# Attention rewritten around f16 parts packed in the contraction, with an fp32 weighing, in a fused cross-attention and mixture-of-experts kernel

## The chip, the cores and the metric

One Trainium2 chip, one of its cores. The time is the device time of one execution in microseconds. The kernel before took 952.19 us, the median of 3 runs (952.13 to 961.56).

## What is computed

A cross-attention block and then a mixture-of-experts block, both with a layer norm ahead and a residual around them. `x` is (4, 1024, 256), the context (4, 154, 256), 16 heads of 16.

```python
q = (layernorm(x) @ Wq.T + bq)         # 4 x 1024 queries, 16 heads of 16
k = (ctx @ Wk.T + bk); v = (ctx @ Wv.T + bv)   # 154 keys in a batch
scores = einsum('bhqd,bhkd->bhqk', q, k) / sqrt(16)
out = einsum('bhqk,bhkd->bhqd', softmax(scores), v)
x = x + out @ Wo.T + bo
n2 = layernorm(x)
probs = softmax(n2 @ router_w + router_b); top_w, top_idx = top_k(probs, 2)
for e in range(8):
    h = gelu(n2 @ expert_up[e].T)      # 1024 wide
    output += comb[:, e:e+1] * (h @ expert_down[e].T)
return x + output
```

## The kernel before, in words

Every engine has a program of its own, written out by hand, and they meet only at semaphores; there is no scheduler, so the order in each program is the order of the work. There are three stages.

**Setup.** Keys are made in fp32 and stored as `KB` (L1030 on ScalarE, L1300 on VectorE): for each head a copy of its 154 keys whose other heads' rows are zero, so that a contraction over 128 rows gives one head. Values are split into three bf16 parts (`vp`, L1311 to L1320), and matmuls with a 0/1 matrix bring them into chunks of 128 (head, key) columns (`pick_values`, L671; copied out by L1046 and L1323).

**Attention** runs over 32 tiles of 128 queries in 16 pairs. The loop is by ticks, one for each tile (`tick`, in the program of each engine), and a tick works at three tiles at once: the scores of tile n, the weighing of tile n-1, and what follows attention for tile n-2. Its steps:
- `scores` (L699): six fp32 matmuls, 128 queries as the loaded operand, `KB` as the moving one, 462 or 308 columns, into three PSUM banks in turn.
- `take_max` (L1128, VectorE): the maximum of each head (a minimum, as the scores are negated). `expo` (L950, ScalarE): 16 exponentials of 128x154, each with its head's maximum as bias, into `SX`.
- `turn_probs` (L712): 20 fp32 transposes of 128x128 put (head, key) on partitions. `take_hi` (L960, ScalarE) and `take_lo` (L1137, VectorE) make two f16 parts of each 512 columns.
- `weigh` (L729): 20 chunks of 5 matmuls (three bf16 parts of the values, two f16 parts of the probabilities, five of the six products), the probabilities as loaded operand, 34 columns moving, summed in the PSUM bank `O`. The sum of the probabilities comes out as a 17th column of each head.
- `normalise` (L1142, L1146), `turn_attn` (L738), `take_atT` (L965), `project_out` (L745), `add_residual` (L1153), the second layer norm (L1157, L1160, `rstd2` on GpSimd L529 and L531, `ln2_apply` L1167), `turn_n2` (L753), `logits` (L760: router weights of 8 columns as loaded operand), `turn_logits` (L765).
- Once a pair: the first layer norm of the next pair, `turn_x` (L680), `project_q` (L689), `take_q` (L932, L933).
- Once a batch of 8 tiles: routing, some 24 small dependent VectorE steps (`route`), `count_experts` on TensorE, and `scatter` on GpSimd: 16 indirect DMAs (L539), four of them in each of four half-pair steps.
- Beside this the weights of the first 4 experts (`EARLY`) are turned into two f16 parts in 32 pieces of 512 columns (`take_piece`: three GpSimd operations, L553, L554, L556).

**Between**: the last batch's routing and scatter (16 indirect DMAs on GpSimd), while the other 4 experts are split in 8 halves of 1 MB (`first_part` L1024 on ScalarE, `second_part` L1215 on VectorE). **Experts**: 71 blocks of 128 rows, each gathered, turned, multiplied with its expert's weights in f16 parts (L881, L895) and added to the output.

Two lines on which steps below rest: the weighing's products, and the loaded operand of the logits.

```python
for n, (probs, part) in enumerate(((hi, 0), (hi, 1), (hi, 2), (lo, 0), (lo, 1))):   # L726
last = mm(PJ[0:E, 0:2 * P], wr_sb[:, c, :], n2T[:, c, :], ...)                      # L760
```

## Time and profile before

| | us |
|---|---|
| median of 3 runs | 952.19 |
| the profiled execution's own time | 955.27 |
| its span, first to last instruction | 953.4 |
| setup, to the first score maximum | 42.1 |
| attention, to the 32nd tile's last exponential | 42.1 to 471 |
| last tiles, routing, scatter, expert weights | 471 to 545 |
| experts | 545 to 953.4 |

"Busy" is the time in which an engine has at least one instruction in flight; matmuls are pipelined, so a matmul's own duration (its mean) is longer than the distance to the next one. An fp32 matmul stands as two records. "Granted clock" is 1.00 when TensorE runs at 2.4 GHz and 0.50 at 1.2 GHz. Where a matmul row says 128*8, only 8 columns of the array are used (8*128: 8 rows).

### The profile page before, as it was taken

The numbers are of one execution on the slowest core, as the hardware profiler recorded it, in microseconds if no ns is written. First come the engines' busy times: TensorE is split into PE (matmuls) and PEld (weight loads), VectorE is DVE, ScalarE is ACT, GpSimd is POOL, SyncE is SP. The second block draws the span as 40 slices with busy tenths as digits, with TensorE's granted clock in tenths as the row PEclk, the third lists the DMA queues.
The fourth block names the chain that finished last, engine by engine and source line by source line (L and its number), as shares of the span: only waits on it lengthen the run. The fifth ranks groups of instructions, "written<-read, shape, count | busy, mean of one in ns | idle before, by whom it ended". The sixth has DMA issues, their size and how long they took to land.

```text
span 953.4 us, 25994 instructions
## 1 busy us (share of the span) xinstructions
PE 825.2 (87%) x7630; PEld 591.7 (62%) x7631; DVE 546.3 (57%) x1295; ACT 533.7 (56%) x1243; POOL 470.3 (49%) x601
## 2 busy tenths in 40 slices
PE   6799999988988889988930199999999999999995
PEld 4577777666766667766710056666676666666663
DVE  5677777767758677787657144444444444444441
ACT  4587777666766667756633154554554454554551
POOL 1013343455523665427648535565565566655542
PEclk9899999989999999999965599999999999999998
DMA  4012222122221333211246179988889898899994
GB/s 148 23 51 63 67 75 75 46 64 48 76 67 46 63 58 92 58 46 49 58 163 220 29 113 145 143 140 137 131 153 143 143 142 144 139 142 141 154 130 54
DMA packets 205489, 94.81 MB, mean 99 GB/s; under 512 B 169024, under 2 KB 197568, under 8 KB 204384
## 3 DMA queue, kind: packets, MB, share of 16 engines
q1 hardware_dynamic: 189648, 75.71, 39.0%
q0 software_dynamic: 15760, 18.05, 13.0%
q8 instruction: 48, 0.79, 0.4%
q14 instruction: 33, 0.27, 0.1%
HBM read 37.28 MB, written 18.03 MB: 58 GB/s over the span
## 4 chain that ended last, share of the span: by engine, by line
PE 36%; DMA 8%; POOL 4%; issue 3%; DVE 2%; ACT 1%; SPq 0%; POOLq 0%; DVEq 0%; ACTq 0%
PE banks L881 16%; PE banks L895 15%; DMA out_dram<-lo,ids 5%; POOL list_dram L539 3%; DMA out_dram<-hi,ids 2%; PE banks L869 1%; PE banks L699 1%; POOL gate L515 1%; PE banks L729 1%; PE banks L745 1%; DVE n L1167 1%; PE banks L712 1%; DMA list_dram<-ent,pos 0%; DMA lst<-list_dram 0%; ACT hi L960 0%
## 5 line engine op out<-in xcount | busy, mean ns | idle before, releaser
L881 PE MATMUL banks<-W,lo 128*128 x852 | 197.7, 382 | 5.4 <-issue 3.8
L950 ACT ACTIVATE SX<-banks,mx 128x154 f32<-128x154 f32 x512 | 163.8, 392 | 68.7 <-DVE mx L1128 68.4
L895 PE MATMUL banks<-W,SX 128*128 x1704 | 197.8, 273 | 1.4 <-DVE lo L1406 1.3
L1399 DVE SCALAR_TENSOR_TENSOR vp<-SX,vp 128x512 f16<-128x512 f32 x142 | 98.5, 693 | 165.9 <-ACT vp L1081 163.9
L895 PEld LDWEIGHTS banks<-W,SX 128*128 128x128 f16 x1704 | 166.3, 98 | 36.7 <-issue 3.0
L699 PE MATMUL banks<-W 128*128 (+2 forms) x384 | 173.7, 543 | 5.0 <-issue 3.2
L515 POOL TENSOR_TENSOR gate<-gate 128x1 f32<-128x1 f32 x158 | 81.8, 518 | 145.7 <-DMA out_dram<-lo,ids 43.5
L881 PEld LDWEIGHTS banks<-W,lo 128*128 128x128 f16 x852 | 83.8, 98 | 93.7 <-issue 11.4
L1137 DVE TENSOR_TENSOR lo<-banks,hi 128x512 f16<-128x512 f32 x160 | 109.8, 687 | 41.8 <-ACT hi L960 40.9
L1128 DVE TENSOR_REDUCE mx<-banks 128x3 f32<-128x462 f32 (+1 forms) x192 | 110.6, 576 | 40.0 <-PE banks L699 37.6
L960 ACT ACTIVATE hi<-banks 128x512 f16<-128x512 f32 x160 | 96.0, 601 | 53.0 <-PE banks L712 50.2
L1077 ACT ACTIVATE SX<-banks 128x512 f32<-128x512 f32 x142 | 84.8, 597 | 72.0 <-PE banks L881 69.2
L712 PEld LDWEIGHTS banks<-cst,SX 128*128 128x128 f32 x640 | 80.8, 143 | 55.7 <-issue 44.3
L729 PE MATMUL banks<-vp,hi 128*128 128x34 bf16 (+1 forms) x1920 | 97.3, 178 | 20.2 <-DVE attn L1146 20.2
L729 PEld LDWEIGHTS banks<-vp,hi 128*128 128x128 f16 x1920 | 94.4, 96 | 26.7 <-issue 24.3
L614 POOL DMA_INDIRECT out_dram<-lo,ids x54 | 86.6, 1604 | 32.9 <-issue 30.6
L1069 ACT ACTIVATE lo<-banks 128x256 f16<-128x256 f32 x71 | 27.2, 384 | 130.4 <-PE banks L869 128.8
L712 PE MATMUL banks<-cst,SX 128*128 128x128 f32 x640 | 97.5, 276 | 2.0 <-DVE lo L1137 2.0
L1081 ACT ACTIVATE vp<-SX 128x512 f16<-128x512 f32 x142 | 89.4, 629 | 6.2
L729 PE MATMUL banks<-vp,lo 128*128 128x34 bf16 (+1 forms) x1280 | 92.7, 177 | 0.0
L539 POOL DMA_INDIRECT list_dram<-ent,pos x64 | 71.8, 1122 | 17.1 <-issue 16.7
L604 POOL DMA_INDIRECT hi<-n_dram,idg x71 | 73.5, 1035 | 11.2 <-issue 9.9
(133 smaller groups left out, 1011.6 us busy)
## 6 DMA issues: line engine op xcount, KB each, us to landing
W<-experts_dram SPq DMA_DIRECT2D x32, 256.0 KB
SX<-experts_dram SPq DMA_DIRECT2D x6, 1024.0 KB, 6.5
xt<-x_dram SPq DMA_DIRECT2D x16, 256.0 KB
xr<-x_dram SPq DMA_DIRECT2D x32, 128.0 KB, 2.8
out_dram<-x SPq DMA_DIRECT2D x32, 128.0 KB
n_dram<-n SPq DMA_DIRECT2D x32, 128.0 KB
SX<-vp SPq DMA_TRANSPOSE x142
vp<-experts_dram SPq DMA_DIRECT2D x2, 1024.0 KB, 8.6
```

What stands on the lines that cost most here:

```text
L515: nc.gpsimd.tensor_tensor(gate[:, 1:2], gate[:, 0:1], gate[:, 0:1], ALU.add).then_inc(gate_step, 1)
L539: pool.indirect_dma_start(out=list_dram, out_offset=bass.IndirectOffsetOnAxis(ap=pos[:, k, t:t + 1], axis=0), in_=ent[:, t, k, :], in_offs ...
L699: mm(SC[g % SLOTS][:, 0:w * SK], qT[:, c, par, :], KB[:, bass.ds((p // BATCH_PAIRS) * COLS + (c * HALF + h * SK), w * SK)], start=True, st ...
L712: last = nc.tensor.transpose(PT[(par + j) % 2][:, c * P:(c + 1) * P], SX[:, par, (4 * j + c) * P:(4 * j + c + 1) * P], ident)
L729: last = mm(O[:, h0 * VH:h0 * VH + w], probs[:, c * P:(c + 1) * P], Vcur[:, at:at + w], start=c == 0 and n == 0, stop=c == CHUNKS - 1 and ...
L881: last = mm(UP[par][u], xgT[:, par, xa, c, :], W16[:, bass.ds(v + (at + wa * PIECE), PIECE)], start=c == 0 and n == 0, stop=c == DC - 1 an ...
L895: last = mm(Y[:, 0:D], hT[slot][:, k // 4, ha, k % 4], W16[:, bass.ds(v + (at + wa * PIECE), D)], start=k == 0 and n == 0, stop=k == F // ...
L950: last = A(SX[:, par, head * SK:(head + 1) * SK], SC[g % SLOTS][:, h * SK:(h + 1) * SK], ACT.Exp, bias=mx[:, head:head + 1], scale=-1.0)
L960: A(hi[:, j * 4 * P:(j + 1) * 4 * P], PT[(par + j) % 2], ACT.Copy).then_inc(hi_done, 1)
L1128: V.tensor_reduce(mx[:, h:h + w], SC[g % SLOTS][:, 0:w * SK].rearrange("p (h k) -> p h k", k=SK), AX.X, ALU.min).then_inc(s_max, 1)
L1137: V.tensor_tensor(lo[:, at], PT[(par + j) % 2], hi[:, at], ALU.subtract).then_inc(pt_empty, 1)
L1399: V.scalar_tensor_tensor(hN[slot][:, u, 1], hh[:, par, u * 512:(u + 1) * 512], H_SCALE, hN[slot][:, u, 0], ALU.mult, ALU.subtract).then_in ...
```

## The change

**Scores.** Queries and keys are split into f16 parts. A duo of heads (`DUOS` = 8) takes 96 rows of the contraction: 32 rows of queries' first part, 32 of their second part, 32 of the first part again, against the keys' first, first and second parts. `KP` holds the keys so packed, made in the setup by `keys(j)` on three engines; `QP` holds the queries, put in place by `pack`, 12 SBUF-to-SBUF DMAs a pair on the SP queue. The scores are taken twice. First `scores`: 8 f16 matmuls of 308 columns, only for the maxima (`take_max`, 8 of 308 columns, into two banks). Then `split_max` makes two f16 parts of the 16 maxima, `turn_max` turns them, and `place_max` (ScalarE) writes them to rows 96 to 127 of `QP`, so that `shifted_scores` gives scores less their maximum, keys on partitions and queries on the free axis, in 20 chunks of 128 (every fifth chunk is two matmuls of 64 output rows).

**Exponentials** are then 5 of 128x512 without bias. The 20 transposes, `take_hi` and `take_lo` are gone.

**Weighing** is fp32: 24 matmuls, values (`Vt`, 34 columns: two heads of 17) as the loaded operand, 128 columns of `SX` moving. The output lies on PSUM partitions 0 to 33 or 64 to 97 (`SIDE` = 64), alternately. It comes out with heads on partitions, so `take_weighed` (ScalarE) and `turn_weighed` (4 fp32 transposes) are added before `normalise`.

**Logits** take the tokens as loaded operand; `turn_logits`, its copy and `take_lg` go, `take_logits` adds the bias on VectorE. **Expert weights**: 6 experts (48 pieces, one and a half a tick) in the attention stage, the first part by ScalarE (`first_piece`), two GpSimd operations (`second_piece`) instead of three; 2 experts (4 halves) after it. **Scatter**: one tile's two indirect DMAs a tick. **Loops** are written out. **Values** in the setup: 15 fp32 matmuls a batch, of which five have one row in the contraction (the bias).

```diff
-EARLY = 4
+EARLY = 6
+SLOTS = 4
+UNITS = 8
...
-            def turn_probs(k, par, j):
...
-            def weigh(k, par, pair, j):
...
+            def scores(n, j):
...
+                if DUOS * n + j > 1:
+                    pe.wait_ge(s_max, DUOS * n + j - 1)
+                mm(SC[j % 2][:, 0:DUO], QP[p % 2][0:PACK, j, par * P:(par + 1) * P], KP[0:PACK, n // BATCH_TILES, j, :],
+                   start=True, stop=True).then_inc(s_full, 1)
...
+                mm(MT[0:2 * H, 0:P], mh[:], ident16[:], start=True, stop=True).then_inc(m_full, 1)
...
+            def shifted_scores(k, g):
...
+                if g == 0:
+                    pe.wait_ge(m_rows, k + 1)
+                if turn > 1:
+                    pe.wait_ge(exp_done, turn - 1)
                 for c in range(4):
...
+                    for quad, s, _, key, n, row in chunk(4 * g + c):
+                        last = mm(ST[turn % 2][row:row + n, c * P:(c + 1) * P], KP[:, k // BATCH_TILES, 2 * quad + s, key:key + n],
+                                  QP[p % 2][:, 2 * quad + s, par * P:(par + 1) * P], start=True, stop=True)
+                last.then_inc(st_full, 1)
...
+            def weigh(k, g):
...
+                for i in range(4 * g, 4 * g + 4):
+                    for quad, s, kind, _, _, _ in chunk(i):
+                        last = mm(O[s * SIDE:s * SIDE + 2 * VH, quad * P:(quad + 1) * P],
+                                  Vt[:, k // BATCH_TILES, quad, s, kind].rearrange("p s v -> p (s v)"), SX[:, k % 2, i * P:(i + 1) * P],
+                                  start=quad == 0 and kind == 0, stop=quad == QUADS - 1 and kind == KINDS - 1, skip_group_check=True)
                 last.then_inc(pv_done, 1)
...
+            def turn_weighed(m):
...
+                pe.wait_ge(o_taken, m + 1)
+                for quad in range(QUADS):
+                    last = nc.tensor.transpose(O[:, quad * P:(quad + 1) * P], OS[:, quad * P:(quad + 1) * P], ident)
+                last.then_inc(o_turned, 1)
```

TensorE's order in a tick:

```diff
+                shifted_scores(k, 0)
+                scores(n, 0)
+                shifted_scores(k, 1)
+                scores(n, 1)
+                turn_weighed(m)
+                if more:
+                    turn_x(p + 1)
+                scores(n, 2)
+                scores(n, 3)
+                weigh(k, 0)
+                shifted_scores(k, 2)
+                scores(n, 4)
+                turn_attn(m)
+                if par == 0 and (p, "count") in PJ_USE:
+                    count_experts((p - 2) // BATCH_PAIRS - 1)
+                if more:
+                    project_q(p + 1, 0)
+                scores(n, 5)
+                weigh(k, 1)
+                scores(n, 6)
+                if more:
+                    project_q(p + 1, 1)
+                shifted_scores(k, 3)
+                scores(n, 7)
+                weigh(k, 2)
+                shifted_scores(k, 4)
+                weigh(k, 3)
+                turn_max(n)
+                if late:
+                    turn_n2(p - 2)
+                project_out(m)
+                weigh(k, 4)
+                if late:
+                    logits(p - 2)
```

ScalarE's (`more` and `late` are even ticks), VectorE's and GpSimd's:

```diff
+                take_weighed(m)
+                expo(k, 0)
+                expo(k, 1)
...
+                if more:
+                    take_xnT(p + 1)
+                expo(k, 2)
+                take_atT(m)
+                if more:
+                    take_q(p + 1)
+                expo(k, 3)
+                expo(k, 4)
+                place_max(n)
+                if par == 0 and pair_there(p - 2):
+                    take_n2T(p - 2)
+                for i in pieces_of(n):
+                    first_piece(i)
...
+                normalise(m)
+                take_max(n, 0)
+                take_max(n, 1)
+                if par == 1 and pair_there(p - 2):
+                    take_logits(p - 2)
+                ln2_apply(n - 3)
...
+                take_max(n, 2)
+                if coming:
+                    ln1_stats(p + 2, 0)
+                take_max(n, 3)
...
+                take_max(n, 4)
+                if coming:
+                    ln1_aggr(p + 2)
+                take_max(n, 5)
...
+                take_max(n, 6)
+                if more:
+                    take_q_rest(p + 1)
+                take_max(n, 7)
+                split_max(n)
+                if coming:
+                    ln1_apply(p + 2)
+                add_residual(m)
...
+                if tile_there(n - 3):
+                    rstd2(n - 3)
+                if tile_there(n - 2):
+                    residual(n - 2)
+                routed, t = divmod(n - 13, BATCH_TILES)
...
+                if par == 1 and pair_there(p + 2):
+                    rstd1(p + 2)
+                for i in pieces_of(n):
+                    second_piece(i)
```

## Rows read from the trace of the kernel before

**Rows 1.** The page's 40 slices of the span: busy tenths, granted clock

```profile
PE   6799999988988889988930199999999999999995
PEclk9899999989999999999965599999999999999998
```

**Rows 2.** Busy time by stretch: us, each engine busy (instructions), clock, DMA share, GB/s

```profile
94.50:172.00 77.50, 74.46 (x897) 56.30 (x896) 57.48 (x130) 55.71 (x161) 30.62 (x43) 1.00 0.23 68
...
545.00:953.40 408.40, 390.96 (x2696) 266.01 (x2696) 171.22 (x421) 201.06 (x355) 222.90 (x277) 0.98 0.88 135
```

**Rows 3.** The same of the maxima's tile alone: six VectorE reductions to a tile of queries

```profile
42.10:94.50 52.40, 17.20 (x30) 25.33 (x80) 1.00 0.20 62
94.50:172.00 77.50, 20.76 (x36) 30.77 (x97) 1.00 0.23 68
172.00:289.10 117.10, 27.66 (x48) 41.00 (x128) 0.96 0.23 60
```

**Rows 4.** TensorE groups in 94.5 to 172: count, busy us, mean ns, idle before

```profile
L699 PE MATMUL banks<-W 128*128 x73 | 32.7, 535 | 0.0
L712 PE MATMUL banks<-cst,SX 128*128 128x128 f32 x122 | 18.4, 273 | 0.0
L729 PE MATMUL banks<-vp,hi 128*128 128x34 bf16 x360 | 18.2, 177 | 3.0 <-DVE attn L1146 3.0
L745 PE MATMUL banks<-wo_sb,atT 128*128 128x256 f32 x24 | 6.2, 379 | 0.0
```

**Rows 5.** ScalarE, VectorE and GpSimd groups in 94.5 to 172

```profile
L950 ACT ACTIVATE SX<-banks,mx 128x154 f32<-128x154 f32 x97 | 31.1, 391 | 9.0 <-DVE mx L1128 9.0
L1128 DVE TENSOR_REDUCE mx<-banks 128x3 f32<-128x462 f32 (+1 forms) x36 | 20.8, 577 | 6.2 <-PE banks L699 5.8
L1137 DVE TENSOR_TENSOR lo<-banks,hi 128x512 f16<-128x512 f32 x30 | 20.6, 687 | 8.4 <-ACT hi L960 8.4
L960 ACT ACTIVATE hi<-banks 128x512 f16<-128x512 f32 x30 | 18.0, 601 | 8.9 <-PE banks L712 8.4
L556 POOL TENSOR_TENSOR W<-W 128x512 f32 x6 | 6.9, 1153 | 1.1 <-POOL W L554 1.1
L553 POOL TENSOR_TENSOR W<-W,w_scale 128x512 f32<-128x512 f32 x6 | 6.2, 1036 | 0.0
```

**Rows 6.** Timeline of TensorE and its loads: start us, length us, line, count

```profile
256.78 0.77 PE L699 MATMUL banks<-W 128*128 x2
257.56 1.03 PE L760 MATMUL banks<-n2T,wr_sb 128*8 128x256 f32 x4
...
259.40 0.60 PE L712 MATMUL banks<-cst,SX 128*128 128x128 f32 x4
...
257.56 0.53 PEld L760 LDWEIGHTS banks<-n2T,wr_sb 128*8 128x8 f32 x4 [0.50 <-DVE x L1153]
258.52 0.30 PEld L699 LDWEIGHTS banks<-W 128*128 128x128 f32 x2 [0.43 <-issue]
...
281.57 0.94 PE L699 MATMUL banks<-W 128*128 x2
...
281.97 0.14 PEld L712 LDWEIGHTS banks<-cst,SX 128*128 128x128 f32 x1 [0.20 <-issue]
```

**Rows 7.** Timeline of the setup, ScalarE and TensorE

```profile
12.83 6.16 ACT L1030 ACTIVATE W<-banks,bkm,cst 128x616 f32<-128x616 f32 x8
...
21.38 3.62 PE L652 MATMUL banks<-W,SX 128*128 128x256 f32 x16
...
41.07 2.31 PE L699 MATMUL banks<-W 128*128 128x462 f32 x6 [0.86 <-ACT W L1046]
```

**Rows 8.** Groups in 499 to 533; last, the scatters in 100 to 400

```profile
L539 POOL DMA_INDIRECT list_dram<-ent,pos x16 | 24.6, 1539 | 4.3 <-issue 3.8 <-POOL gate L515 0.5
L1215 DVE SCALAR_TENSOR_TENSOR W<-SX,W 128x2048 f16<-128x2048 f32 x6 | 13.6, 2297 | 3.0 <-ACT W L1024 2.9
...
L539 POOL DMA_INDIRECT list_dram<-ent,pos x32 | 31.5, 984 | 8.6 <-issue 8.6
```

More of the change, by code:

```diff
@@ L723, in weigh @@
                     pe.wait_ge(attn_done, k)
-                for c in range(4 * j, 4 * j + 4):
-                    h0 = P * c // SK
-                    w = VH if h0 == H - 1 else 2 * VH
-                    for n, (probs, part) in enumerate(((hi, 0), (hi, 1), (hi, 2), (lo, 0), (lo, 1))):
-                        at = c * VCOLS + part * 2 * VH
-                        last = mm(O[:, h0 * VH:h0 * VH + w], probs[:, c * P:(c + 1) * P],
-                                  Vcur[:, at:at + w], start=c == 0 and n == 0,
-                                  stop=c == CHUNKS - 1 and n == 4, skip_group_check=True)
@@ L816, in body @@
-            def body(p, b, counts=False):
-                if pair_there(p):
-                    pe.wait_ge(pj_empty, pj_first(p, b, counts) - (1 if p is not 0 else 0))
-                tick(p, 0, b, counts)
-                if pair_there(p):
-                    pe.wait_ge(q_ready, p + 1)
-                tick(p, 1, b)
-            pe.wait_ge(wv_in, 32)
-            values(0)
-            values(1)
+                more = par == 0 and pair_there(p + 1)
+                late = par == 0 and pair_there(p - 2)
@@ L851, in _ @@
-            for p in range(LAST_BODY, PAIRS + 2):
-                body(p, (p - 2) // BATCH_PAIRS, counts=p == LAST_BODY + 1)
-            count_experts(B - 1, pj_use(PAIRS + 2, B, "count"))
-            pe.wait_ge(pj_empty, pj_use(PAIRS + 2, B, "count") + 1)
+            project_q(0, 1)
+            for j in range(4, DUOS):
+                keys(j)
+            pe.wait_ge(wv_in, 32)
+            pe.wait_ge(init_done, 5)
+            for f in range(2):
+                mm(O[:, f * D:(f + 1) * D], one_row[:], bv_row[:], start=True, stop=True)
@@ L944, in expo, with take_weighed, place_max @@
+            def take_weighed(m):
+                if not tile_there(m):
+                    return
+                act.wait_ge(pv_done, TURNS * (m + 1))
+                if m > 0:
+                    act.wait_ge(o_turned, m)
+                A(OS[:], O, ACT.Copy).then_inc(o_taken, 1)
+            def place_max(n):
                 if not tile_there(n):
                     return
[L946 to L951 removed]
@@ L952, in expo @@
[L952 to L964 removed]
+                p, par = divmod(n, 2)
@@ L1119, in ln1_apply, with take_q_rest @@
                 last.then_inc(ln1_step, 1)
-            def take_max(n, g):
+            def take_q_rest(p):
+                dve.wait_ge(q_hi, p + 1)
+                if p > 0:
+                    dve.wait_ge(packed[(p - 1) % 2], 16 * 12 * ((p - 1) // 2 + 1))
+                for f in range(DC):
+                    last = V.scalar_tensor_tensor(ql[:, f, :], PJ[:, f * 2 * P:(f + 1) * 2 * P], bq_sb[:, f:f + 1], qh[:, f, :],
+                                                  ALU.add, ALU.subtract)
+                last.then_inc(pj_empty, 1)
@@ L1335, in _ @@
-            for p in range(LAST_BODY, PAIRS + 2):
-                body(p, (p - 2) // BATCH_PAIRS, routes=p in (LAST_BODY, PAIRS + 1), counts=p == LAST_BODY + 1)
-            route(B - 1, 4, count=pj_use(PAIRS + 2, B, "count"))
-            for u in range(3):
+            ln1_apply(0)
+            dve.wait_ge(set_step, 4)
+            for j in range(4):
+                keys(j)
+            dve.wait_ge(wq_in, 32)
+            take_q_rest(0)
+            for j in range(4, DUOS):
+                keys(j)
@@ L1340, in _ @@
+            ln1_stats(1, 0)
+            ln1_stats(1, 1)
+            ln1_aggr(1)
+            ln1_apply(1)
+            dve.wait_ge(wts_in, 64)
+            for n in range(TICKS + 2):
+                tick(n)
+            route(B - 1, 4, count=PJ_USE[PAIRS + 2, "count"])
+            for u in range(2):
                 second_part(u)
```

1018 lines of the change are left out of this document (446 added, 572 removed).

## The prediction

> **What bounds the kernel now.** I read the slices of the page first, then stretches, then groups, then the timeline at the places that the change touches. [rows 1] show two plateaus of a busy TensorE with a hole between them in which its clock is at half. The second plateau, the experts, is 408 us at 391 busy [rows 2] and the change leaves it alone. In the attention plateau TensorE is busy 74.46 of 77.50 us while VectorE has 57.48 and ScalarE 55.71 [rows 2]: TensorE is the bound, the others have a quarter of slack. [rows 3] give the pace, six maxima to a tile: 36 in 77.5 us is 12.9 us a tick without routing, 48 in 117.1 is 14.6 with it. All 32 tiles take 429 us (42.1 to 471). So what counts is the length of a tick on TensorE, and how often it stands still in it.
>
> **TensorE's work in a tick.** From [rows 4]: scores 32.7/6 = 5.4 us busy, 20 transposes 18.4/6 = 3.1, weighing about 3 to 5 with its two parts interleaved; the change takes all of it away. What it puts there I price by distances in [rows 6]: four fp32 records of 256 columns take 1.03 us at a mean of 0.38, so (1.03-0.38)/3 = 0.217 us each, or two cycles a column at 2.4 GHz; four transposes of 128 columns take 0.60 at 0.273, so 0.109 each.
> - Maxima's scores: 8 of 308 f16 columns, one cycle a column: 8 x 0.13 = 1.05 us.
> - Shifted scores: 24 f16 matmuls of 128 columns. No such form is in the trace; the ends are 0.025 us (an f16 load with 34 columns, as in L729) and 0.109 (fp32). I take half of 0.109: 1.2 us.
> - Fp32 weighing: 24 matmuls, two records of 0.109 each: 5.2 us if they stand in line. The outputs lie alternately on lower and upper PSUM partitions, so two neighbours use different halves of the array and could run together: then 24 x 0.109 plus a tail for each of the five groups, 3.2 us. No row shows two halves at work. I take 3.2 and keep 5.2 for the range.
> - Turning the weighed tile 0.43, the maxima 0.06. What stays (turning x, the attention and n2, two projections, logits) comes to 2.8 us a tick by the same distances.
>
> Sum 8.7 us. But narrow operands cost a stop. In [rows 6] L760, with 8 columns of the array, follows L699 and its weights load at 257.56, when the last L699 matmul has ended (256.78+0.77), and L699's weights after it load at 258.52 behind 0.43 us of idle loads. Between two full-width lines this isn't so: L712's weights load at 281.97 while L699 runs to 282.51. By distances it is 0.18 us lost going in and 0.20 coming out. The rows can't say whether width or something else of L760 does it, though the wait shown there, VectorE's, was long over. The new tick goes from full width to half or quarter width and back 17 times (weighing five times, the half-width fifth chunks of the shifted scores four times, the turned maxima): 17 x 0.19 = 3.2 us. Bounds: nothing, and 17 x 0.43 = 7.3. I take 3.2: 11.9 us of work and stops, against 12.4 busy before [rows 2].
>
> The Trainium skill bears on both. "TensorEngine Tiling (Array Packing)", Key Properties, says that a change of tiling mode drains TensorE, and that is what the loads in [rows 6] look like. The same section and "TensorE: Matmul & The Clock Gate", Measured speedup vs the span model, say that column tiles run side by side (3 of them 2.38 times as fast). By the first rule alone the tick is 13.9 us of work, by both 11.9.
>
> **The waits of a tick.** The new order makes one chain through all engines. It runs from `place_max` of one tick (copying 32x1024 on ScalarE: 0.601 us for 512 columns against 0.39 for 154 [rows 5] gives 0.6 ns a column, 0.9 to 1.1 us; call its end zero) to the next:
> - ScalarE, even tick: two pieces and `take_weighed` at 0.6 us each, done at 1.8. TensorE turns to 2.5, `normalise` ends at 3.4, two maxima (0.36 apart) free the banks, `scores` 2 and 3 go at 3.9 and 4.3. TensorE stood still some 1.4 us.
> - VectorE's next is `ln2_apply`, which waits for `rstd2`, queued on GpSimd behind two `second_piece`. One operation there is 1.04 to 1.15 us [rows 5]; the scaling one may be cheaper with one input. So the pieces end between 4.1 and 5.2, `rstd2` about 0.85 later, `ln2_apply` (0.9) between 5.9 and 7.0. Behind it wait `take_max` 2 to 7. TensorE, through `weigh` 0 and shifted group 2 at 6.1, loses 0 to 1.0 us for `scores` 4.
> - From `scores` 4 TensorE has 6.3 us in a row: attention turn 0.2, q 1.74, three scores 0.4, weighing groups 1 to 3 with stops 2.7, shifted groups 3 and 4 with stops 1.0, the stop for the maxima 0.2. ScalarE's `take_q`, VectorE's `take_q_rest` (0.84), the last maximum and `split_max` end beside it. Then 0.25 and `place_max`. An even tick is 13.9 to 14.7; I take 13.9, the cheap scaling.
> - Odd tick: TensorE is still at n2, the projection, weighing 4 and the logits for 2.2 us, so it comes late to the turning (3.3); the maxima then go behind `normalise`, `take_logits`, `ln2_apply`, and `scores` 5 goes at 7.6. Then 4.2 us of TensorE and 1.3 to `place_max`: 13.2.
>
> Mean 13.6 us against 12.9 without routing. Routing costs before: 14.6-12.9 = 1.7 us a tick over 8 ticks [rows 3], 26 us in all over the stage (429 less 30 x 12.9 and 16 for the first two). After, scattering is one tile a tick (3 us of GpSimd between `residual` and the pieces, which fit while GpSimd waits for `first_piece`), and the VectorE steps are part hidden: 3 us a batch, 9 in all. Attention: 6 + 10.5 for the first two ticks, 30 x 13.6 = 408, 9: 433.5 against 429, so **+4**.
>
> ScalarE's and VectorE's savings are real (16 exponentials 31.1/6 = 5.2 us become 5 x 0.6; `take_hi` 3.0 and `take_lo` 3.4 go [rows 5]) but they are hidden: they shorten no step of the chain above. `pack` is 12 DMAs a pair on the SP queue; it has more than a tick from `take_q_rest` to the next pair's first scores, so I cost it nothing, and if SP fell behind, TensorE would wait at `scores` 0.
>
> **Setup.** Before, the first scores are at 41.07 [rows 7]. After: keys are 8 duos of 8 records, 8 x 2.1 = 16.4 us of TensorE, half clock at first, from about 10 us; with turning and q they end near 31. VectorE and ScalarE keep step (616 columns are 0.77 us [rows 7]). Values are 4 batches of 30 records (about 2.6 us at 0.109 or less; before, 16 records of 256 took 3.62 [rows 7]), and each of the five bias matmuls has one row, so up to 10 stops of 0.19: 3.6 to 5.5 a batch. First scores at 46 to 54; I take 50, **+9**.
>
> **Between.** GpSimd's 16 scatters end the stretch: 24.6 us at a mean of 1.54, where 32 in the attention stage have 0.98 [rows 8]. Eight halves of 2.3 us on VectorE lie beside them; four go: half of the 16 x 0.56 = 9 us, -5, and four more gate operations +1: **-4**. Last tiles as before. Experts 0.
>
> Sum: +4 +9 -4 = +9 on the profiled execution's 955.27, so 964. That execution lies 3 us above the median of the runs, so the forecast in the metric is 961.
>
> **Rivals.**
> - *Halves of the array don't run side by side* (slower). The weighing takes 5.2 and not 3.2 us; 0.44 a group, five groups, 31 ticks: +68, less what the waits take up, so 1010 to 1029. For it: no row shows an overlap, and every row of the weighing now is full width. Against it: the kernel alternates the halves. It decides once weighing takes over 4 us a tick.
> - *Narrow operands cost little, the chain is looser* (faster). Were the stop of L760 something of its own, 3.2 us a tick go; then ScalarE's and VectorE's chain stays, about 12.2 us a tick: 31 x 1.4 = 43 less, 918. For it: two narrow forms only, each once a pair. Against it: the same 0.2 us before and after.
> - *The chain is longer* (slower): GpSimd's scaling costs 1.04 like L553, and 1.5 to 2.5 us of waiting at the start of each tick lets the clock fall at times. It was 0.96 to 1.00 in the stage [rows 3], with waits of 1 us for `attn` [rows 4]. Tick 14.7: +33, 995.
> - *Most hidden after all*: TensorE's 11.9 of work with waits of 0.3: 30 x 1.4 = 42 less, joined with the second rival.
>
> **How the numbers follow.** Forecast 0.40 (own range 940 to 985), side by side fails 0.20, looser or hidden 0.28, longer chain 0.12. A measurement of this kernel tells about 1% from no change, so "faster" is under 942.7 and "slower" over 961.7. Faster: 0.27 and 0.09 of the forecast's own range, 0.36. Same: 0.18 (0.01 from the looser case). Slower: 0.46. Range 905 to 1030.
>
> **What would show it.** A tick (8 maxima) of 13.2 to 13.9 us. Weighing rows of two records 0.1 us apart for different halves, else the first rival. Loads after a change of width beginning at the end of the last matmul, else the second. TensorE idle before `turn_weighed` and `scores` 2; VectorE idle before `ln2_apply` on GpSimd, else the pieces are cheap. First scores near 50. ScalarE and VectorE busy under 60% in attention. The forecast is wrong if the tick is under 12.5 or over 14.5.

## The result, and the profile after

The changed kernel takes 1036.85 us (median of four executions, 1030.36 to 1047.81) against 955.92 us (four, 952.13 to 961.56): ratio 1.082, 95% interval 1.071 to 1.093. It is slower, by 81 us, where 961 was forecast; 1036.85 lies just outside the range of 905 to 1030. The profiled execution is the longest of the four: 1047.81 us with a span of 1046.0, 92.6 us over the span before. It is a slow one beside the other three (1030.4 to 1040.7), and the half clock of its setup, described under e4, is 11 us by itself, so not all of the 92.6 us belongs to the 81 between the medians.

Where the 92.6 us are, by stretch. First the page's 40 slices, TensorE's busy tenths and its granted clock, which answer to [rows 1].

```profile
PE   5988887977888888887985107999999999999996
...
PEclk9758888888798978979768557999999999999999
```

Before, the clock's digits in the first plateau were 8 and 9, and nearly all 9. Now 7 and 8 prevail: TensorE loses its full clock again and again. By stretch (us, busy time of TensorE, its loads, VectorE, ScalarE, GpSimd, then clock, DMA share, GB/s), to be read beside [rows 2]:

```profile
0.00:63.00 63.00, 50.35 (x200) 33.30 (x201) 25.53 (x51) 13.12 (x30) 17.18 (x27) 0.80 0.20 56
...
131.00:257.00 126.00, 103.52 (x827) 68.95 (x827) 67.63 (x206) 52.12 (x93) 45.79 (x56) 0.84 0.24 72
...
640.00:1046.00 406.00, 386.52 (x2677) 263.15 (x2675) 169.93 (x418) 197.33 (x350) 219.97 (x274) 0.99 0.88 135
```

- Setup: the first maximum starts at 63.7 us, before at 42.2: **+21.5** (forecast +9).
- Attention, from there to the end of the last tile's last exponential: 496.5 us (to 560.15) against 428.0 (to 470.20), **+68.5** (forecast +4). TensorE was busy 74.46 of 77.50 us [rows 2]; now it is busy 103.52 of 126, at a clock of 0.84 where it had 1.00.
- From there to the first expert products: 73.3 (to 633.43) against 75.2 (to 545.40), -1.9 (forecast -4). Experts 412.6 against 408.0, +4.6; the experts' code is the same, and executions of one kernel differ by more than that.

So nearly all of the loss is in the two places that the change rewrote. The pace in attention, taken from the maxima as in [rows 3] (eight reductions to a tick now; us, VectorE's busy time in them, TensorE's clock, DMA share, GB/s), an odd tick and an even one:

```profile
131.70:143.80 12.10, 3.69 (x8) 0.86 0.29 87
143.80:162.60 18.80, 3.61 (x8) 0.82 0.22 67
```

From first maximum to first maximum, odd ticks take 10.6 to 14.0 us and even ticks with pieces to split 17.9 to 19.7. The forecast's 13.2 and 13.9 were counted from the end of one `place_max` to the end of the next, which divides a pair at other points; the sum of a pair is the same by either count: 27.1 forecast, 30.8 here. The groups of two batches, 131 to 385 us, that answer to [rows 4] and [rows 5] (line, engine, operation, count, busy us, mean ns, idle before):

```profile
L688 PE MATMUL banks<-SX,W 128*34 128x128 f32 x768 | 73.9, 309 | 0.0
...
L652 PE MATMUL banks<-W,area 96*128 96x308 f16 x128 | 44.6, 349 | 40.8 <-DVE mx L1092 39.6
L676 PE MATMUL banks<-area,W 128*128 128x128 f16 x256 | 35.3, 231 | 0.0
...
L521 POOL TENSOR_SCALAR lo<-lo 128x512 f32<-128x512 f32 x12 | 17.9, 1495 | 64.1 <-ACT W L965 64.1
...
L523 POOL TENSOR_TENSOR W<-lo,W 128x512 f16<-128x512 f32 x13 | 15.1, 1158 | 1.1
```

TensorE's idle time is all in front of the maxima's score products (L652), 40.8 us that VectorE's maxima end. GpSimd's scaling of a piece (L521) takes 1.50 us; in [rows 5] the same scaling, written as a product of two tensors, took 1.04. `place_max` (L942, in the timeline below) takes 1.01 us, as estimated. The waits of the same stretch (engine, line, what it waited for: us in all, times, longest) say who is behind VectorE:

```profile
PE banks L652 <- DVE mx L1092: 39.6, 28, 2.8
...
DVE mx L1092 <- PE banks L652: 31.5, 30, 1.9
...
DVE n L1138 <- POOL rs L505: 20.8, 8, 3.1
```

VectorE's `ln2_apply` (L1138) waits 8 times for GpSimd's `rstd2` (L505), once in each pair, up to 3.1 us. One even tick, in the timeline (start us, length us, engine, line), shows the chain from end to end:

```profile
139.73 1.01 ACT L942 ACTIVATE area<-banks 32x1024 f16<-32x1024 f32 x1 [0.21 <-PE banks L661]
...
143.85 0.85 DVE L1092 TENSOR_REDUCE mx<-banks 128x2 f32<-128x308 f32 x2
...
144.19 1.49 POOL L521 TENSOR_SCALAR hi<-hi 128x512 f32<-128x512 f32 x1
144.38 0.10 PEld L652 LDWEIGHTS banks<-W,area 96*128 96x128 f16 x1 [1.06 <-DVE mx L1092]
...
145.77 1.16 POOL L523 TENSOR_TENSOR W<-hi,W 128x512 f16<-128x512 f32 x1
...
147.15 0.57 POOL L505 TENSOR_TENSOR rs<-rs,half_pow 128x1 f32<-128x1 f32 x1
...
147.75 0.80 DVE L1138 TENSOR_SCALAR n<-x,mv,rs 128x256 f32<-128x256 f32 x1 [3.04 <-POOL rs L505]
148.48 1.48 DVE L1092 TENSOR_REDUCE mx<-banks 128x2 f32<-128x308 f32 x3
...
149.00 0.44 PE L652 MATMUL banks<-W,area 96*128 96x308 f16 x1 [2.81 <-DVE mx L1092]
...
149.66 1.92 PE L639 MATMUL banks<-xnT,wq_sb 128*128 128x256 f32 x4
...
153.42 1.05 PE L639 MATMUL banks<-xnT,wq_sb 128*128 128x256 f32 x4
...
157.38 1.01 ACT L942 ACTIVATE area<-banks 32x1024 f16<-32x1024 f32 x1 [0.46 <-PE banks L661]
...
170.60 1.01 ACT L942 ACTIVATE area<-banks 32x1024 f16<-32x1024 f32 x1 [0.21 <-PE banks L661]
```

Read it from the top: `place_max` of the tick before ends at 140.74 (L942); the second of two second pieces ends at 146.93 (L523), `rstd2` behind it at 147.72, `ln2_apply` runs to 148.55, the third maximum to 148.95, and score product 4 starts at 149.00, after 2.81 us in which TensorE did nothing. Then look at L639, one and the same four products: 1.92 us at 149.66 and 1.05 at 153.42. The granted clock is at half in between (the row has the columns of the stretches above):

```profile
146.70:153.40 6.70, 4.40 (x19) 3.00 (x20) 2.53 (x5) 0.51 (x2) 1.63 (x4) 0.50 0.12 44
```

It falls to 1.2 GHz at 146.6, 0.4 us into the long stop and some 2 us behind a shorter one (the 1.06 us ahead of 144.38), and is back at 2.4 GHz at 153.5, 4.5 us after the long stop. So the trace can't say which of the two stops makes it fall.

### The profile page after: what moved, and what is told of

It is laid out like the page before. It is cut to its first block and busy times, and to the rows that moved or that the text cites. A ratio compares the mean times of both kernels' runs of the same rounds, so it can differ in the third digit from the quotient of the medians.

```text
span 1046.0 us, 20965 instructions
## 1 busy us (share of the span) xinstructions
PE 864.6 (83%) x6218; PEld 577.1 (55%) x6219; DVE 477.2 (46%) x1301; ACT 433.7 (41%) x765; POOL 506.7 (48%) x627
## 5 line engine op out<-in xcount | busy, mean ns | idle before, releaser
L1361 DVE SCALAR_TENSOR_TENSOR area<-SX,area 128x512 f16<-128x512 f32 x142 | 98.7, 695 | 169.6 <-ACT area L1036 169.6
L927 ACT ACTIVATE SX<-banks 128x512 f32<-128x512 f32 x160 | 93.4, 597 | 159.6 <-PE banks L676 159.6
L1092 DVE TENSOR_REDUCE mx<-banks 128x2 f32<-128x308 f32 x256 | 115.9, 470 | 95.4 <-PE banks L652 93.3
L688 PE MATMUL banks<-SX,W 128*34 128x128 f32 x1536 | 151.0, 313 | 1.0 <-DVE attn L1114 1.0
L652 PE MATMUL banks<-W,area 96*128 96x308 f16 x256 | 90.7, 359 | 73.8 <-DVE mx L1092 71.8
L688 PEld LDWEIGHTS banks<-SX,W 128*34 128x34 f32 x1536 | 100.1, 126 | 43.4 <-issue 30.4
L1032 ACT ACTIVATE SX<-banks 128x512 f32<-128x512 f32 x142 | 84.9, 598 | 75.1 <-PE banks L846 72.2
L521 POOL TENSOR_SCALAR lo<-lo 128x512 f32<-128x512 f32 x24 | 35.9, 1496 | 119.2 <-ACT W L965 119.2
L676 PE MATMUL banks<-area,W 128*128 128x128 f16 (+1 forms) x768 | 92.3, 243 | 1.5 <-ACT area L942 1.5
L1036 ACT ACTIVATE area<-SX 128x512 f16<-128x512 f32 x142 | 89.4, 630 | 6.2
L521 POOL TENSOR_SCALAR hi<-hi 128x512 f32<-128x512 f32 x24 | 35.9, 1497 | 111.9 <-ACT W L965 111.9
L652 PEld LDWEIGHTS banks<-W,area 96*128 96x128 f16 x256 | 27.3, 107 | 104.3 <-DVE mx L1092 93.6
L676 PEld LDWEIGHTS banks<-area,W 128*128 128x128 f16 (+1 forms) x768 | 51.6, 106 | 48.8 <-issue 27.2
```

Source lines behind the costliest of these rows:

```text
L652: mm(SC[j % 2][:, 0:DUO], QP[p % 2][0:PACK, j, par * P:(par + 1) * P], KP[0:PACK, n // BATCH_TILES, j, :], start=True, stop=True).then_inc ...
L676: last = mm(ST[turn % 2][row:row + n, c * P:(c + 1) * P], KP[:, k // BATCH_TILES, 2 * quad + s, key:key + n], QP[p % 2][:, 2 * quad + s, p ...
L688: last = mm(O[s * SIDE:s * SIDE + 2 * VH, quad * P:(quad + 1) * P], Vt[:, k // BATCH_TILES, quad, s, kind].rearrange("p s v -> p (s v)"), ...
L927: A(SX[:, k % 2, g * 4 * P:(g + 1) * 4 * P], ST[turn % 2], ACT.Exp, scale=HD ** -0.5).then_inc(exp_done, 1)
L1036: A(hN[slot][:, u, 0], hh[:, par, of], ACT.Copy, scale=H_SCALE).then_inc(h_hi, 1)
L1092: V.tensor_reduce(mx[:, 2 * j:2 * j + 2], SC[j % 2][:, 0:DUO].rearrange("p (h k) -> p h k", k=SK), AX.X, ALU.max).then_inc(s_max, 1)
```

## The experiments

The theory from that reading, A: every even tick pays a stop behind GpSimd's second pieces, and pays again in granted clock. Rivals: B, TensorE's own work and its stops at changes of width set the tick, and waits only fill what they leave; C, for the setup, the one-row bias products. Times are medians (lowest to highest). The kernel before, run again beside each group of runs, had medians of 951.8 to 956.3, so groups can differ by 4 or 5 us. "First" and "last" are the starts of the first maximum of tile 0 and of tile 31 in the profiled execution.

| run | edit to the changed kernel | us | first | last |
|---|---|---|---|---|
| changed kernel | | 1036.9 (1030.4 to 1047.8) | 63.7 | 542.0 |
| e1_pool_tt | scaling of a piece with two tensors | 1028.1 (1019.4 to 1037.7) | 53.9 | 524.9 |
| e2_pieces_later | second pieces one tick later | 971.8 (963.8 to 975.6) | 51.8 | 469.8 |
| e3_warm | long stop filled | 1020.8 (1008.1 to 1027.8) | 64.8 | 521.0 |
| e4_bias_rows | bias product over 128 rows | 1025.6 (1019.3 to 1026.8) | 49.0 | 523.7 |
| e5_ln2_late | ln2_apply behind the maxima | 975.4 (972.6 to 977.7) | 53.6 | 474.8 |
| e6_later_norm | e2, and two maxima ahead of normalise | 938.0 (930.5 to 946.5) | 53.9 | 433.2 |
| e7_later_fill | e2, and short stop filled | 953.3 (943.6 to 966.4) | 54.0 | 446.8 |
| e9_norm_only | two maxima ahead of normalise | 1011.7 (1000.0 to 1015.5) | 63.2 | 517.3 |
| e10_warm_fill | both stops filled | 985.7 (980.9 to 996.5) | 52.0 | 486.2 |
| e11_later_norm_rows | e6 and e4 | 921.1 (915.5 to 926.5) | 47.2 | 421.7 |
| e12_all_four | e11 and e1 | 920.2 (918.0 to 920.9) | 49.4 | 428.8 |

**e1, the cheaper scaling alone.**

```diff
-                G.tensor_scalar(early_piece[i % SLOTS], early_piece[i % SLOTS], W_SCALE, None, ALU.mult).then_inc(piece_up, 1)
+                G.tensor_tensor(early_piece[i % SLOTS], early_piece[i % SLOTS], w_scale[:].broadcast_to([P, PIECE]), ALU.mult).then_inc(piece_up, 1)
```

> Edit: GpSimd's scaling of a piece is a TENSOR_TENSOR with a broadcast scale instead of a TENSOR_SCALAR; nothing else. The trace of the changed kernel has the TENSOR_SCALAR of 128x512 at 1.50 us, [rows 5] has a TENSOR_TENSOR of the same size with the broadcast scale at about 1.04. Theory A (in every even tick ln2_apply, and with it score product 4 and all behind it, waits for two second pieces and then rstd2 on GpSimd): the wait of 3.0 us before ln2_apply falls by 2 x 0.46 = 0.9 us in each even tick with pieces, about 14 of them, so 13 us off, and a little more if the clock falls for a shorter time: 1015 to 1026. Theory B (the tick is set by TensorE's own work and the stops at changes of width; the wait only fills what they leave): the time stays within 3 us of the changed kernel's 1037.

The stop before score product 4 fell from 2.81 to 1.84 us, just the 0.9 expected, and even ticks from 18.8 to 17.4. But odd ticks went from 12.0 to 13.3: the half-clock stretch is as long as before and now reaches into them. Attention from first to last is 471.0 us, in e4 (same order, TENSOR_SCALAR) 474.7. So the gain in the median, 9 us, is between the theories and within the scatter of both; this run alone decides nothing.

**e2, the second pieces out of the way of `rstd2`.**

```diff
-                for i in pieces_of(n):
+                for i in pieces_of(n - 1):
                     second_piece(i)
+            for i in pieces_of(TICKS + 1):
+                second_piece(i)
```

> Edit: GpSimd makes the second pieces of tick n in tick n+1, behind that tick's rstd2 and residual, so that rstd2 finds GpSimd free. Theory A: the waits of ln2_apply for rstd2 (20.8 us in 8 ticks between 131 and 385 us) all but vanish, even ticks fall from 18.8 us to the 13.2 of odd ones or 14.7 at most, TensorE's clock stays at its full level through a tick, and 14 to 15 ticks by 4.1 to 5.6 us is 57 to 84 us off: 953 to 980. Theory B (work and width changes set the tick): even ticks stay over 17 us, at most 15 us off. A third outcome, at 985 to 1015: the wait goes but the clock still falls in each pair, so that the stretch at half of it was not the wait's doing.

971.8: 65 us off, as A expects, by moving one loop on an engine that is half idle. `ln2_apply` no longer appears among the waits. Even ticks take 13.8 us where they took 18.8 (12.6 by the forecast's count, which had 13.9). B falls.

**e5, the same wait removed on VectorE's side.** GpSimd stays exactly as in the changed kernel.

```diff
                 take_max(n, 1)
...
-                ln2_apply(n - 3)
...
                 split_max(n)
+                ln2_apply(n - 3)
```

> Edit: VectorE does ln2_apply of tick n-3 behind the eighth maximum and the splitting of the maxima instead of between the second and the third; GpSimd's order and its TENSOR_SCALAR are those of the changed kernel. Theory A, from its other end: with nothing between the second and third maximum TensorE no longer waits in the middle of an even tick, while the second pieces still delay rstd2 as before. Even ticks fall from 18.8 us to 14 to 15 us: 60 us off or a little less, since turn_n2 at the end of the even tick may now wait up to 0.5 us for the normalised rows: 965 to 990. If GpSimd were late in another way (the pieces and not rstd2 are what the tick ends on, or the work and the width changes set it): 1020 to 1037.

975.4, the same as e2 within the scatter. The pieces are as late as ever; it matters only that the third to eighth maximum stand behind something that waits for them. That confirms the place of the wait from its other end.

**e3 and e10, the clock by itself.** The stops stay; TensorE does useless products in them.

```diff
                 shifted_scores(k, 2)
+                if par == 0 and 4 < n < TILES:
+                    for _ in range(6):
+                        mm(MT[:, 256:512], wq_sb[:, 0, 0:P], wq_sb[:, 0, :], start=True, stop=True)
                 scores(n, 4)
```

> Edit: in each even tick from 6 on TensorE gets six fp32 products of 128x256 (0.43 us each at the full clock, 2.6 us together) into free columns just before score product 4, that is into the 2.8 us in which it waits; the chain through GpSimd is as it was. Theory A with the clock as a cost of its own: the granted clock no longer falls to half behind the wait, the 6.8 us at half clock of a pair (where TensorE's work takes twice its time) shrink by 2.5 to 3.4 us, 14 pairs, so 35 to 48 us off: 989 to 1002. If the clock falls all the same or costs nothing: the time stays or grows by up to 10 us, 1037 to 1047. If the wait itself was no wait of the chain but TensorE's own lateness, 2.6 us more of work in each even tick shows in full: 1073.

1020.8: a gain, where more work with nothing else changed could only lose, but a third of what was expected. The clock was full in one stretch of 82 us from 138 on and fell again in each group of routed ticks and at the other, shorter stop. So e10 fills that one too (two such products ahead of `scores(n, 2)`, every tick):

> Edit: the changed kernel with its two stops per tick left as they are, and filled: six fp32 products of 128x256 ahead of score product 4 of each even tick, two ahead of score product 2 of every tick, all into free columns. It measures what the fallen clock costs by itself. Expected: TensorE's granted clock is full from the first even tick with pieces on to the end of attention, a pair takes 16.8 + 10.6 = 27.4 us (both lengths are in the run with the six products alone, in the ticks that had no fall) instead of 30.8 to 33.6, attention 438 us plus some 8 for the routed ticks instead of 478; 1000 to 1010. What is left over the run with the second pieces later and the same two products (953) is the price of the wait: 14 times 3.0 us, 42 us. If the clock were no cost of its own, 1037 or more.

985.7, 51 us under the changed kernel, with 78 + 62 products more to do. The same stretches as above, an even tick and an odd one, then the clock over two batches:

```profile
125.00:141.80 16.80, 3.61 (x8) 1.00 0.21 64
141.80:152.40 10.60, 3.63 (x8) 1.00 0.38 110
```

```profile
131.00:385.00 254.00, 238.97 (x2032) 167.81 (x2030) 147.03 (x453) 117.57 (x208) 126.91 (x155) 0.99 0.28 78
```

16.8 and 10.6 are as expected, the total is 14 to 24 us better: the setup of this execution was the quick one (first maximum at 52.0), and attention took 434.2 us from first to last against 478.3. The clock's price in attention is thus 44 us, or more if the added products cost anything. With the long stop alone filled (e3) attention took 456.2, so each of the two stops has about half of it, 22 us.

**e7, the long stop gone and the short one filled.**

> Edit: the second pieces one tick later, and besides two fp32 products of 128x256 into free columns ahead of score product 2 of each tick (0.43 us each at the full clock, 0.86 us together), in the stop of 0.83 to 1.27 us that is there. The stop itself stays. Theory A with the clock as a cost of its own: without an idle stretch the granted clock stays at its full level through attention; the stretches at half of it (3.4 to 6.8 us in each pair of 27.3 us) lose 1.5 to 3 us a pair, 15 pairs: 22 to 45 us off 972, 927 to 950, and odd and even ticks of 12.0 and 12.5 us. If such short stops don't move the clock: 972, or up to 10 us more.

953.3 over ten executions, 3 us above the expected band; the profiled one, 943.6, is the shortest. Its pairs take 24.4 us (10.6 and 13.8) at full clock:

```profile
131.00:385.00 254.00, 234.93 (x2124) 163.16 (x2124) 165.41 (x494) 128.45 (x228) 144.66 (x180) 1.00 0.35 88
```

Attention is 392.8 us, 41.4 under e10: that is the price of the wait for GpSimd at full clock, 14 ticks of 3.0. (By the medians the two runs are 32 us apart: this trace is e7's shortest execution.) Three ends of `place_max` in e7, ahead of an even tick, behind it and behind the odd one, give the ticks by the forecast's count, 12.6 and 11.8 us:

```profile
118.51 1.01 ACT L947 ACTIVATE area<-banks 32x1024 f16<-32x1024 f32 x1 [0.21 <-PE banks L663]
...
131.11 1.01 ACT L947 ACTIVATE area<-banks 32x1024 f16<-32x1024 f32 x1 [0.46 <-PE banks L663]
...
142.91 1.01 ACT L947 ACTIVATE area<-banks 32x1024 f16<-32x1024 f32 x1 [0.21 <-PE banks L663]
```

**e6, the short stop itself.** In e2 TensorE still stood for 1.27 us of each odd tick and 0.83 of each even one ahead of `scores(n, 2)`.

```diff
-                normalise(m)
                 take_max(n, 0)
                 take_max(n, 1)
+                normalise(m)
```

> Edit: the second pieces one tick later, as in the run before last of this kind (972), and besides VectorE takes the first two maxima of a tick ahead of the normalising of the weighed values, not behind it. In that run TensorE still idles 1.27 us (odd ticks, 0.83 in even ones) ahead of score product 2 of every tick, because VectorE's first maximum stands behind RECIPROCAL and attn, which wait for turn_weighed. Theory D (this second stop of each tick costs its length, and the half-clock stretches of 3.4 to 6.8 us a pair follow from it): 32 ticks by 0.7 us is 22 us, and clock given back makes it up to 45 us: 930 to 955. Rival: weigh(k, 0) now waits for the normalising in its place (it needs O free), nothing is gained: 965 to 975.

938.0, 34 us under e2 ("the run before last of this kind" is e2) and **faster than the kernel before**, by 2.7% (ratio 0.973, interval 0.964 to 0.982, so a gain of less than 2% isn't excluded). Two plain ticks, and TensorE at the start of one:

```profile
107.40:117.00 9.60, 3.76 (x8) 1.00 0.32 97
117.00:130.00 13.00, 3.71 (x8) 1.00 0.36 105
```

```profile
153.49 0.60 PE L654 MATMUL banks<-W,area 96*128 96x308 f16 x2
154.62 0.63 PE L690 MATMUL banks<-SX,W 128*34 128x128 f32 x8 [0.53 <-DVE attn L1116]
```

The rival was partly right: the weighing (L690) now waits for `attn`, but 0.27 or 0.53 us where 0.83 or 1.27 stood. The pair takes 22.6 us, 4.7 less than in e2: 1.8 us would be the stop (24.4 in e7 to 22.6 here), the rest is clock given back with nothing filled in (0.97 between 131 and 385 us, 0.89 in e2).

**e9, that edit without the other.**

> Edit: of the run that gave 938 only the second half, the first two maxima ahead of the normalising; the second pieces stay where the changed kernel has them. Theory A: rstd2 still comes behind two second pieces, which begin at ScalarE's first_piece at the end of the odd tick, so the even tick's stop ends no earlier and only the odd ticks get shorter (12.0 to 13.9 now, 9.6 to 12 then): 15 times 1.5 to 2.5 us off, 1000 to 1015. Rival (the order of maxima and normalising was the whole matter, the second pieces only happened to be there): 945 to 975, as much as both together.

1011.7, as A expects. Odd ticks fell to 10.5, and the long stop grew to 3.7 us: what is saved ahead of it is waited out in it, since GpSimd decides when it ends.

**e4, the one-row bias products of the setup.** `one_row` and `bv_row` become 128 rows high, with zeros below row 0 of the bias.

```diff
-                    last = mm(o, one_row[0:1, 0:n], bv_row[:].rearrange("p (h d) -> p h d", d=HD)[:, pick, :],
+                    last = mm(o, one_row[:, 0:n], bv_row[:].rearrange("p (h d) -> p h d", d=HD)[:, pick, :],
```

> Edit: the bias of the values is added by a product over all 128 rows (a ones tile and a tile that holds the bias in row 0 and zeros below) instead of one over a single row; the same number of products and columns. Theory C (in the setup the values take 7.3 us a batch instead of the 3.6 to 5.5 forecast because each of 20 one-row products stops TensorE twice and keeps the clock at half): a batch falls to 5 us or less and attention begins 9 to 12 us earlier, 1025 to 1028. Rival: the values' other cause, narrow fp32 products at half clock whatever the rows: attention begins within 2 us of 63.7 and the time stays.

Median 1025.6 and a first maximum at 49.0. But only part of that is the rows. Among the nine traced kernels that have the one-row form, the first maximum starts at 51.8 to 54.0 in six and at 63.2 to 64.8 in three, the changed kernel's own trace among them. One batch of values in that trace is from 41.09 to 48.43; the same batch in e2's, in the timeline (columns as above):

```profile
38.65 0.71 PE L621 MATMUL banks<-W,SX 128*128 128x128 f32 x4
39.29 0.48 PE L623 MATMUL banks<-bv_row,one_row 1*128 1x128 f32 x2
...
42.90 0.71 PE L621 MATMUL banks<-W,SX 128*128 128x128 f32 x4
```

and in the changed kernel's:

```profile
41.09 1.22 PE L619 MATMUL banks<-W,SX 128*128 128x128 f32 x4
42.24 0.79 PE L621 MATMUL banks<-bv_row,one_row 1*128 1x128 f32 x2
```

The batch takes 4.25 us (42.90 less 38.65) at full clock and 7.3 at half. In e4 the same batch takes 3.16 us. So the changes of rows cost the values 1.1 us a batch, 4.4 in all, and the half clock, when it comes, 11 us. It came in none of the three traces with 128-row bias products (first maxima at 49.0, 47.2 and 49.4) and in three of nine with one-row ones; that is too few to say the rows are its cause.

**e11 and e12, the edits together.**

> Edit: second pieces a tick later, the first two maxima ahead of the normalising (both as in the run at 938), and the bias of the values added by a product over 128 rows. Changes between 128 rows and 1 row cost 0.10 us each in the run of bare products, where such a sequence also ended with the clock at half; the setup has 40 of them. Expected: attention begins at 49 us (49.0 in the run with this edit alone) instead of 53.9, so 5 us off: 930 to 936. If the setup's gain is lost again in attention: 938.

> Edit: as the run with three edits, and GpSimd's scaling as TENSOR_TENSOR with the broadcast scale (1.04 instead of 1.50 us a piece). With the pieces no longer ahead of rstd2, the 0.46 us a piece lies in GpSimd's free time in plain ticks. Expected: no difference to the run with three edits beyond 4 us (at most the routed ticks, in which GpSimd also writes the lists, shorten): 926 to 936. If GpSimd still set the tick, 36 pieces by 0.46 us would show as 16 us: 916.

921.1 and 920.2 us, **3.3 and 3.2% faster than the kernel before** (0.9671, 0.9626 to 0.9717; 0.9678, 0.9642 to 0.9714). The scaling makes no difference once nothing waits for it. e11 lies 17 us under e6 by the medians, where 5 were expected. The traces place 11 of them: 6.7 us are the setup's (47.2 against 53.9), 4.8 attention's. The other 5 or so are no finding: the kernel before was itself 3.7 us quicker beside e11 (951.8) than beside e6 (955.5), and e6's five executions lie 16 us apart.

**e8, widths and rows by themselves.** This kernel computes nothing of the reference but copies x; TensorE runs bare products with nothing to wait for.

> This kernel copies x to its output and computes nothing else; TensorE runs sequences of 32 products of 128 columns of input each, with nothing to wait for, and between them 20 dense f16 products of 512. Output rows (the used columns of the array) and input rows are changed within a sequence. Expected by the prediction's term (0.19 us at each change of width): f16, all of full width: 0.055 us each, 1.8 us the sequence; f16, 128 and 64 columns in turn: 31 changes, 5.9 us more, 7.7 us; f16, 34 columns at 0 and at 64 in turn: no more than 1.8, less if the two halves run side by side; f16, 128 rows and 96 rows in turn: 1.8 if a change of rows is free, 7.7 if it stops as a width does; f16 128 rows and 1 row in turn: the same question for the bias of the values; fp32, full: 0.22 us each, 7 us; fp32, 34 columns always at 0: 7 us; fp32, 34 columns at 0 and 64 in turn: 3.5 us if side by side, 7 us if not; f16 and fp32 of full width in turn: 4.4 us if a change of type is free. If there is no such stop (rival: what the prediction read as a stop was loading and draining at a wait), the sequences in turn last as long as their products alone.

The timeline of four of the sequences (start, length of a record, line): f16 of 128 and 64 columns in turn; f16 of 34 columns at 0 and at 64; f16 of 128 rows and of 1; fp32 of 34 columns at 0 and at 64.

```profile
36.01 0.23 PE L60 MATMUL banks<-half 128*128 128x128 f16 x1
36.17 0.24 PE L61 MATMUL banks<-half 128*64 128x128 f16 x1
36.34 0.23 PE L60 MATMUL banks<-half 128*128 128x128 f16 x1
...
48.51 0.22 PE L64 MATMUL banks<-half 128*34 128x128 f16 x1
48.51 0.22 PE L65 MATMUL banks<-half 128*34 128x128 f16 x1
48.56 0.22 PE L64 MATMUL banks<-half 128*34 128x128 f16 x1
...
60.43 0.23 PE L73 MATMUL banks<-half 1*128 1x128 f16 x1
60.58 0.23 PE L72 MATMUL banks<-half 128*128 128x128 f16 x1
...
95.64 0.27 PE L84 MATMUL banks<-full 128*34 128x128 f32 x1
95.65 0.27 PE L85 MATMUL banks<-full 128*34 128x128 f32 x1
95.75 0.27 PE L84 MATMUL banks<-full 128*34 128x128 f32 x1
```

Read the starts, not the lengths. All of one width: a product every 0.056 us. Widths in turn: 0.168 a product at full clock, so a change costs 0.11, not 0.19. Rows 128 and 1 in turn: 0.16, so 0.10. Rows 128 and 96, as in the tick: 0.058, free. Two halves of the array: two f16 products every 0.056 and two fp32 records every 0.109, where fp32 always at column 0 takes 0.109 for each one. f16 and fp32 in turn cost 0.06 a pair more than alone. The stop is real and costs less than forecast; the halves run side by side, at the 0.109 us for two neighbours that the forecast used.

## Why the prediction was wrong

**The step that failed** is the even tick of the chain: "So the pieces end between 4.1 and 5.2, `rstd2` about 0.85 later, `ln2_apply` (0.9) between 5.9 and 7.0 ... TensorE ... loses 0 to 1.0 us for `scores` 4", of which I took the lower end. The place was right, the size was not. Counted from `place_max`'s end (140.74 in the timeline above), the pieces ended at 6.2, `ln2_apply` at 7.8, and TensorE lost 2.81 us. Three things are in the difference. GpSimd's scaling took 1.50 us, outside the bound: "the scaling one may be cheaper with one input" had no row behind it, and the only row near it said 1.04 for a different instruction. The third maximum, 0.47 us, stands between `ln2_apply` and `scores` 4 and was left out. And TensorE came there at 5.4, not at 6.1. Priced by e7 against e10, that wait is 41 us of attention.

**The clock was not priced.** The forecast's 13.9 us had every product at 2.4 GHz, and the fall stood only in a rival of chance 0.12. From `scores` 4 to `place_max` the forecast was 6.3 and 0.25 us; the timeline has 8.4 (149.00 to 157.38), e3's has 6.3. By the forecast's count the even tick was to be 13.9 and is 17.65 (140.74 to 158.39): `scores` 4 goes at 8.25 and not at 6.1, and what stands behind it takes 1.8 us more. Over attention the clock is 44 us, about half of it from the long stop and half from the short one (e3, e10), beside the 41 us of the long stop itself. The Trainium skill, "TensorE: Matmul & The Clock Gate", HAM oscillation, describes a kernel whose clock falls once in every pass because each pass has a wait of some 3 to 5 us in it; the traces agree on the pattern, though the stops here are only 0.83 to 2.81 us: one or two falls in each pair of ticks, and none for 403 us in e7, where the long stop was gone and the short one filled.

**The odd tick, forecast 13.2, is 13.2 by the same count** (158.39 to 171.61; others are up to 14.7), and that is luck, since two errors cancel. At full clock and without the long stop e7 has 12.6 for an even tick and 11.8 for an odd one, 1.3 and 1.4 under the forecast. The stops at changes of width were forecast 17 x 0.19 = 3.2 us; by e8's 0.11 they are 1.9, which is that 1.3. No run takes the stops out of the tick itself, so this is an estimate that fits. Half clock then put back what they had saved.

**What held.** The two halves of the array run side by side, in e8 and in the kernel: in e6's timeline eight records of the weighing take 0.63 us with the last one's 0.27, where eight in line at 0.109 would take 1.03. So the first rival (1010 to 1029), whose time is the nearest to the measured one, is false: it would have been nearly the right number for a wrong reason. Shifted scores were estimated at 0.050 us a product (1.2/24); 0.056 is measured. `place_max` held. That the savings of ScalarE and VectorE buy nothing by themselves was not tested apart. The third rival, the longer chain, has the right mechanism and was priced at a tick of 14.7 and 995 us; measured, 478.3/31 = 15.4. It took 1.04 us for GpSimd's scaling, which takes 1.50.

**Setup**, forecast first scores at 50 and 3.6 to 5.5 us a batch of values: at full clock e2 has 51.4 and 4.25, which is right. The profiled execution had it at half clock, 7.3 us a batch and 11 us more. **Between:** the last 16 scatters, from the first's start to the last's end, went from 30.6 us (501.67 to 532.3) to 26.9 (591.23 to 618.13), and their own time from 24.6 to 19.7, as forecast; from there to the first expert products it is 15.3 us against 13.1, which takes half of it back.

The ladder of a plain pair of ticks sums it up: 30.8 us as changed, 27.4 with the clock held (e10), 24.4 without the wait for GpSimd (e7), 22.6 without the one for `normalise` (e6). The forecast was 27.1, and two tiles took 25.8 before [rows 3]. So the change's idea was worth 3 us a pair, and two queue orders around it, neither of them in the new computation, cost 8, the fallen clock included.

## What to carry to other kernels

When a change frees an engine, go through what each in-order queue puts ahead of the operation that the critical engine will wait for. Here it was optional work (weights to be split for later) ahead of a 0.6 us `rstd2`, and a `normalise` ahead of two maxima; moving the first cost nothing that the runs show, moving the second a new wait of 0.27 to 0.53 us. A stop of TensorE that repeats in each pass has a second price in granted clock: here 44 us of attention for two such stops, beside the 41 us of the longer one. Filling the stops with useless products measures that price in one run. And a duration taken for "the same work, another instruction" needs a row of that instruction, or a bound on both sides.

## What the runs showed of the hardware beyond that

TensorE's clock can fall with no idle time in the trace. In e8, a single execution, the sequence with 128 and 64 columns in turn runs without a gap, behind dense products at full clock, and within it the clock goes to half; three windows, first the end of the sequence of one width, then the two parts of the sequence in turn (us, busy TensorE, its loads, GpSimd, clock):

```profile
29.60:31.30 1.70, 1.70 (x32) 1.70 (x31) 0.00 (x0) 1.00 0.00 0
35.70:39.70 4.00, 4.00 (x25) 2.33 (x24) 0.00 (x0) 1.00 0.00 0
39.80:41.50 1.70, 1.70 (x8) 0.82 (x7) 0.00 (x0) 0.50 0.00 0
```

The 1.70 us of the first row hold 32 products of one width, those of the last row 8 in turn at half clock. TensorE counts as busy throughout, but its loads were busy for 2.33 of the 4.00 us before the clock fell at 39.8, and for all of the 1.70 us with one width. Why the clock fell stays open. The same happened in the sequence with 128 rows and 1 (0.50 from 63.7 on), and in none of the others. The second surprise is GpSimd's scaling of a 128x512 fp32 tile: 1.50 us as TENSOR_SCALAR with a constant, 1.04 as TENSOR_TENSOR with the constant broadcast from a 128x1 tile (e1), though the latter reads two operands.
